# A vision tower with a routed feed-forward: half-row score matmuls, router weights folded into the projections, and an embedding in fp32

**Profiler page.** The page is one execution under the profiler, slowest core; times in us unless marked ns, Lnnn a source line. Parts: engine busy times, 40 slices in busy tenths (PEclk is TensorE's granted clock), DMA queues, the critical chain, the costliest instruction groups (busy, mean ns, idle before and its releaser), DMA issues.

```text
span 2032.6 us, 67165 instructions
## 1 busy us (share of the span) xinstructions
PE 1788.2 (88%) x19494; PEld 1462.2 (72%) x19495; DVE 1610.4 (79%) x4636; ACT 1284.5 (63%) x2724; POOL 1332.5 (66%) x2244
## 2 busy tenths in 40 slices
PE   2479999999999999999999999998711399999998
PEld 2458787878787777778787878776411299988997
DVE  4578999999999999999999999997338666665664
ACT  0157777676767676777777676765222277766765
POOL 4356767676767677676767676763258467776775
PEclk9779999999999999999999999998555599999999
DMA  6022222231222222222222121210044111111110
GB/s 139 22 55 55 66 50 70 48 72 48 69 50 65 55 61 59 57 63 54 65 50 69 48 72 48 69 35 25 10 136 126 48 49 55 56 51 50 52 54 25
DMA packets 129558, 119.51 MB, mean 59 GB/s; under 512 B 11180, under 2 KB 123087, under 8 KB 129365
## 3 DMA queue, kind: packets, MB, share of 16 engines
q1 hardware_dynamic: 117102, 97.36, 20.2%
q0 software_dynamic: 12384, 21.21, 3.0%
HBM read 87.40 MB, written 35.59 MB: 61 GB/s over the span
## 4 chain that ended last, share of the span: by engine, by line
PE 83%; issue 6%; DVE 5%; DMA 2%; POOL 1%; ACT 1%; SPq 1%; POOLq 0%; DVEq 0%; ACTq 0%
PE ps L626 13%; PE ps L1401 9%; PE ps L1417 8%; PE ps L602 8%; PE ps L668 7%; PE ps L734 7%; PE ps L653 7%; PE ps L609 6%; PE ps L693 2%; PE ps L694 2%; PE ps L678 2%; PE ps L775 2%; PE ps L755 2%; PE ps L774 1%; DMA gb<-in_gr_dram 1%
## 5 line engine op out<-in xcount | busy, mean ns | idle before, releaser
L971 DVE TENSOR_REDUCE mx<-ps 128x2 f32<-128x394 f32 x768 | 410.4, 554 | 28.2 <-PE ps L734 27.9
L484 ACT ACTIVATE pt<-ps 128x394 f32<-128x394 f32 x768 | 356.1, 494 | 75.0 <-PE ps L653 69.0
L626 PE MATMUL ps<-wfs,xs 121*128 121x193 f16 x3072 | 307.3, 251 | 14.1 <-DVE xs L925 12.2
L385 POOL TENSOR_TENSOR qks<-qk,qks 128x192 f16<-128x192 f32 x256 | 154.3, 623 | 225.8 <-ACT qks L510 225.8
L626 PEld LDWEIGHTS ps<-wfs,xs 121*128 121x128 f16 x3072 | 271.9, 99 | 25.5 <-issue 14.6
L653 PE MATMUL ps<-q2t,kms 128*128 128x197 f16 x1536 | 247.5, 249 | 9.0 <-ACT pt L484 2.2
L734 PE MATMUL ps<-kms,qt 128*128 128x394 f16 x768 | 237.8, 337 | 4.9 <-DVE mx L971 4.8
L1526 DVE TENSOR_TENSOR hl<-hf,hh 128x512 f16<-128x512 f32 x171 | 119.0, 696 | 154.3 <-ACT hh L1323 154.3
L1401 PE MATMUL ps<-xt,w1s 128*128 128x256 f16 x1710 | 200.6, 276 | 1.8 <-issue 1.8
L602 PE MATMUL ps<-wst,t 128*128 128x384 f16 (+1 forms) x1280 | 190.9, 288 | 5.0 <-DVE rb L977 4.9
L1294 POOL DMA_INDIRECT out_dram<-orow,xr x114 | 146.7, 1287 | 65.1 <-issue 51.6
(11 more groups left out here) (245 smaller groups left out, 4554.5 us busy)
## 6 DMA issues: line engine op xcount, KB each, us to landing
xb<-in_xt_dram SPq DMA_DIRECT2D x64, 741.1 KB
xr<-records SPq DMA_DIRECT2D x57, 196.0 KB, 2.5
hp<-hx SPq DMA_DIRECT2D x64, 96.0 KB
hr<-hp SPq DMA_DIRECT2D x64, 96.0 KB
f<-in_L_ffn_w_dram SPq DMA_DIRECT2D x8, 576.0 KB
wr<-in_wr_dram SPq DMA_DIRECT2D x1, 3630.0 KB
hp<-hx SPq DMA_DIRECT2D x64, 51.0 KB
hr<-hp SPq DMA_DIRECT2D x64, 51.0 KB
```

Source lines behind the costliest of these rows:

```text
L385: pool.tensor_tensor(qks[:, 1 - p, t, HEADS * w:HEADS * (w + 1), 1 + w, :], src[:, w, :, :], hi[:, w, :, :], ALU.subtract).then_inc(S["qk_ ...
L484: act.activation(pt[:, kt, 2 * g:2 * g + 2, :].rearrange("p c n -> p (c n)"), ps[:, 2 + u % 2, 0:2 * TOK], ACT.Exp, scale=HD ** -0.5).then ...
L626: last = pe.matmul(ps[:, 6, t * 256:t * 256 + D + 1], xs[:, a, k, t * P:(t + 1) * P], wfs[:, w, k, :], start=(k == 0 and j == 0), stop=(k ...
L971: dve.tensor_reduce(mx[:, q, 2 * g:2 * g + 2], ps[:, u % 2, 0:2 * TOK].rearrange("p (b n) -> p b n", b=2), AX.X, ALU.max).then_inc(S["s_ma ...
```

**Starting point.**

| what | value |
|---|---|
| median of 3 executions | 2028.04 us (2026.45 to 2033.26) |
| the profiled execution | 2034.42 us, span 2032.6 us |
| TensorE busy, whole span | 1788.2 us (88%) |
| VectorE, ScalarE, GpSimd busy, whole span | 1610.4, 1284.5, 1332.5 us |
| 700 to 900 us: TensorE, weight loads, VectorE, ScalarE, GpSimd busy | 197.89, 157.55, 183.65, 144.82, 140.80 us |
| granted TensorE clock from 700 to 900 us | 1.00 of full speed |
| executions of one per-image line in 222 us (700 to 922) | 11 |
| router's logits, four fp32 matmuls (timeline) | start 706.35, next work starts 707.51 us |
| turning the tokens for the router, four transposes (timeline) | start 717.82, next work starts 718.16 us |
| six fp16 transposes of a head group (timeline) | start 714.28, next work starts 714.55 us |
| ScalarE's square of the pixels, 121x1568 (mean of 11) | 1501 ns |

**Task.**

```python
h = tn @ W + b                                   # patch embedding, tn = layernorm of 16x16 patches with four shifted copies
h = concatenate([cls_tok, h], axis=1)            # 64 images x 197 tokens x 192
# attention: 12 heads of 16, rotary positions
qkv = layernorm(h) @ W_qkv + b_qkv
probs = softmax(rope(q) @ rope(k).T / 4); h2 = h + (probs @ v) @ W_out + b_out
# routed feed-forward on xf = layernorm(h2): 8 experts, one expert per token, capacity 1.25 N / 8
probs = softmax(xf @ switch_w + switch_b); routes = argmax(probs)
out = h2 + prob_max * where(keep, expert(xf), xf)
```

**Modification.** The pixels are multiplied as they arrive, in fp32, with fp32 weights: 16 matmuls for an image in place of 48 in fp16, and neither ScalarE, VectorE nor GpSimd makes a high and a low part. The keys lose their zero padding. Each score matmul contracts 64 rows and reads one half of the partitions; the two halves write to two banks, and one reduction or one exponential evacuates both banks. The router's weights are multiplied with the output projection in the setup, and with the layer-norm's columns of the value projection, so that the logits come with the outputs of `context_out` and `values`; the turning of the tokens and the separate logits matmuls go. The copy of the second queries moves from VectorE to ScalarE, that of the keys goes to VectorE whole. The lists of all four engines are put in a new order. In the diff the setup and the list of GpSimd are left out.

```diff
         qks = sb("qks", [P, 2, 2, 2 * HEADS, 4, HD], F16)
-        kms = sb("kms", [P, 2, 6, 2, 256], F16)
...
-                    for name in ("xs_lo0", "xs_lo1"):
-                        wait(sp, S[name], s)
-                        carried(sp)
+                    wait(sp, S["embed"], 4 * s)
...
                         pool.tensor_tensor(rstd1[:, :], mve[:, 0, :], mhalf[:, :], ALU.pow).then_inc(S["ln1_rstd"], 1)
+                        wait(pool, S["near"], 2 * (a - 1))
+                        carried(pool)
+                        pool.wait_ge(S["ln1_rstd"], a + 1)
+                        carried(pool)
+                        pool.tensor_tensor(std1[:, p, :], mve[:, 0, :], rstd1[:, :], ALU.mult).then_inc(S["ln1_std"], 1)
...
-                def pixels_high():
-                    if embeds(s):
-                        act.wait_ge(S[f"x_in{1 - p}"], 16 * (half + p + 1))
-                        wait(act, S["embed"], 4 * (s + 1))
-                        act.activation(xs[:, 0, :, 0:PATCHES], xb[:, 1 - p, :, 0:PATCHES], ACT.Copy).then_inc(S["xs_hi"], 1)
...
                 def exps(u):
                     if on_c:
-                        g, kt = u // 2, u % 2
-                        act.wait_ge(S["st_ps"], 12 * c + u + 1)
-                        wait(act, S["ctx_ps"], 3 * (c - 1) + g // 2 + 1)
-                        act.activation(pt[:, kt, 2 * g:2 * g + 2, :].rearrange("p c n -> p (c n)"), ps[:, 2 + u % 2, 0:2 * TOK],
-                                       ACT.Exp, scale=HD ** -0.5).then_inc(S["exp"], 1)
+                        act.wait_ge(S["st_ps"], 6 * c + u + 1)
+                        wait(act, S["ctx_ps"], 3 * (c - 1) + u // 2 + 1)
+                        act.activation(pt[:, :, 2 * u:2 * u + 2, :].rearrange("p k c n -> p c k n"),
+                                       ps[:, 2:4, 0:2 * TOK].rearrange("p c (k n) -> p c k n", k=2), ACT.Exp, scale=HD ** -0.5).then_inc(S["exp"], 1)
...
-                def keys(u):
-                    if on_m:
-                        act.wait_ge(S["k_ps"], 2 * m + u + 1)
-                        wait(act, S["st_ps"], 12 * (m - 1))
-                        act.activation(kms[0:64, p, 3 * u:3 * u + 3, 0, 0:TOK], half6[0:64, 0:3, 0:TOK], ACT.Copy).then_inc(S["k_cpa"], 1)
+                def queries2(u):
+                    if on_c:
+                        act.wait_ge(S["q2_ps"], 2 * c + u + 1)
+                        wait(act, S["st_ps"], 6 * c)
+                        act.activation(q2t[:, 3 * u:3 * u + 3, 0:TOK], half7[:, 0:3, 0:TOK], ACT.Copy).then_inc(S["q2_cp"], 1)
...
                 def values():
                     if on_m:
                         act.wait_ge(S["v_ps"], m + 1)
                         wait(act, S["ctx_ps"], 3 * (m - 1))
-                        act.activation(va[:, p, :, :, 0:HD], ps[:, 4, 0:2 * D].rearrange("p (t h r) -> p t h r", t=2, r=HD),
-                                       ACT.Copy).then_inc(S["v_cp"], 1)
+                        both = ps[:, 4, 0:2 * (D + EXPERTS)].rearrange("p (t c) -> p t c", t=2)
+                        act.activation(va[:, p, :, :, 0:HD], both[:, :, EXPERTS:].rearrange("p t (h r) -> p t h r", r=HD), ACT.Copy).then_inc(S["v_cp"], 1)
+                        act.wait_ge(S["ln1_std"], m + 1)
+                        wait(act, S["lga"], m - 1)
+                        for t in range(2):
+                            act.activation(near[:, p, t, :], both[:, t, 0:EXPERTS], ACT.Copy, scale=std1[:, p, t:t + 1]).then_inc(S["near"], 1)
...
                             wait(pe, S["ho"], 2 * (s + 1))
                             wait(pe, S["t1_cp"], s + 1)
-                        if i < 2:
-                            pe.wait_ge(S[f"xs_lo{i}"], s + 2)
+                            pe.wait_ge(S[f"x_in{1 - p}"], 16 * (half + p + 1))
                         for k in range(KT // 2 * half_k, KT // 2 * (half_k + 1)):
-                            for j, (a, w) in enumerate(((0, 0), (0, 1), (1, 0))):
-                                last = pe.matmul(ps[:, 6, t * 256:t * 256 + D + 1], xs[:, a, k, t * P:(t + 1) * P], wfs[:, w, k, :],
-                                                 start=(k == 0 and j == 0), stop=(k == KT - 1 and j == 2))
+                            last = pe.matmul(ps[:, 6, t * 256:t * 256 + D + 1], xb[:, 1 - p, k, t * P:(t + 1) * P], wfs[:, k, :],
+                                             start=(k == 0), stop=(k == KT - 1))
                         last.then_inc(S["embed"], 1)
...
                 def scores_t(u):
                     if on_c:
-                        g, kt = u // 2, u % 2
-                        pe.wait_ge(S["q2_cp"], 2 * c + (1 if g < 3 else 2))
-                        wait(pe, S["exp"], 12 * c + u - 1)
-                        for i in range(2):
-                            last = pe.matmul(ps[:, 2 + u % 2, i * TOK:(i + 1) * TOK], kms[:, 1 - p, g, i, kt * P:(kt + 1) * P],
-                                             q2t[:, g, 0:TOK], start=True, stop=True)
+                        pe.wait_ge(S["q2_cp"], 2 * c + (1 if u < 3 else 2))
+                        wait(pe, S["exp"], 6 * c + u)
+                        for kt in range(2):
+                            for i in range(2):
+                                r = slice(64 * i, 64 * i + 64)
+                                last = pe.matmul(ps[:, 2 + i, kt * TOK:(kt + 1) * TOK], kms[r, 1 - p, u, kt * P:(kt + 1) * P], q2t[r, u, 0:TOK],
+                                                 start=True, stop=True)
                         last.then_inc(S["st_ps"], 1)
...
                     if on_c:
-                        pe.wait_ge(S["exp"], 12 * c + 4 * g + 4)
+                        pe.wait_ge(S["exp"], 6 * c + 2 * g + 2)
                         if g == 0:
                             pe.wait_ge(S["v_cp"], c + 1)
-                            wait(pe, S["h2"], c)
+                            wait(pe, S["lga"], c)
                         else:
...
                         pe.wait_ge(S["cn"], 2 * (c + 1))
                         for t in range(2):
-                            o = ps[:, 5, t * D:(t + 1) * D]
-                            pe.matmul(o, t2[:, 0, t * P:(t + 1) * P], wf32[:, 0, 0:D], start=True, stop=False)
-                            last = pe.matmul(o, t2[0:65, 1, t * P:(t + 1) * P], wf32[0:65, 1, 0:D], start=False, stop=True)
+                            o = ps[:, 5, t * NF:(t + 1) * NF]
+                            pe.matmul(o, t2[:, 0, t * P:(t + 1) * P], wf32[:, 0, :], start=True, stop=False)
+                            last = pe.matmul(o, t2[0:65, 1, t * P:(t + 1) * P], wf32[0:65, 1, :], start=False, stop=True)
...
-                            last = stacked(ps[:, 4, t * D:(t + 1) * D], p, t, 2 * D, D)
+                            last = stacked(ps[:, 4, t * NF:(t + 1) * NF], p, t, W_SW, NF)
                         last.then_inc(S["v_ps"], 1)
...
                 def maxima(u):
                     if on_m:
-                        q, g = u // 6, u % 6
                         pe.wait_ge(S["q_cp"], 2 * m + (1 if u < 3 else 2))
-                        wait(pe, S["s_max"], 12 * m + u - 1)
-                        pe.matmul(ps[:, u % 2, 0:2 * TOK], qt[:, g, q * P:(q + 1) * P], kms[:, p, g, :, 0:TOK], start=True, stop=True).then_inc(S["s_ps"], 1)
+                        wait(pe, S["s_max"], 6 * m + u)
+                        for q in range(2):
+                            for i in range(2):
+                                r = slice(64 * i, 64 * i + 64)
+                                last = pe.matmul(ps[:, i, q * TOK:(q + 1) * TOK], qt[r, u, q * P:(q + 1) * P], kms[r, p, u, 0:TOK], start=True, stop=True)
+                        last.then_inc(S["s_ps"], 1)
...
-                def turned():
+                def prefix():
+
                     if on_d:
-                        pe.wait_ge(S["h2"], d + 1)
-                        pe.wait_ge(S["q2_cp"], 2 * upto(d + 2))
-                        pe.wait_ge(S["t2_cp"], d + 1)
-                        turn_full(rec[:, p, :, :], D).then_inc(S["t3_ps"], 1)
-
-                def logits():
-                    if on_d:
-                        pe.wait_ge(S["t3_cp"], d + 1)
                         pe.wait_ge(S["rope_b"], 2 * upto(d + 4))
                         pe.wait_ge(S["v_cp"], upto(d + 3))
-                        wait(pe, S["route"], 12 * d - 3)
-                        for t in range(2):
-                            o = ps[:, 4, t * EXPERTS:(t + 1) * EXPERTS]
-                            pe.matmul(o, t3[:, 0, t * P:(t + 1) * P], wf32[:, 0, D:NF], start=True, stop=False)
-                            last = pe.matmul(o, t3[0:64, 1, t * P:(t + 1) * P], wf32[0:64, 1, D:NF], start=False, stop=True)
...
-                def pixels_low():
-                    if embeds(s):
-                        dve.wait_ge(S["xs_hi"], s + 2)
-                        wait(dve, S["embed"], 4 * (s + 1) - 1)
-                        at = slice(0, KT // 2)
```

(159 more changed lines are left out.)

87 lines of the change are left out of this document (26 added, 61 removed).

**Predicted.** TensorE, busy 197.9 of 200 us, was taken to set the image stage's time. Its terms summed to -1.8 us an image; with 0.7 us of waits, net -1.1 to -1.3, times 64: -75 us, giving 1952 us, range 1905 to 2012.

**Outcome.** The edit cost 1.2% of the run time.

The changed kernel took 2055.23 us (median of 4, 2054.78 to 2055.82), the kernel before 2030.65 us (median of 4, 2026.45 to 2035.6). The ratio is 1.012 with a 95% interval of 1.0094 to 1.0147: slower by 1.2%, outside the forecast range, on the other side.

A forecast was written before the change was run, and what follows sets the result against it.

The forecast's parts named there:

- the gain of an image: Image stage: net -1.1 to -1.3 us for an image, times 64 images, -75 us.
- Half-row scores 1.7 us less for an image: TensorE's score matmuls: 4.1 us becomes 2.4 if the two halves run side by side, a pair costing some 100 ns.
- The way to the other side that was named: Image stage: half-row matmuls don't overlap, TensorE's sum falls 0.1 us only, waits add about 0.9; about 2075 us; slower 0.09.
- The embedding adds 1.3 us: TensorE's embedding: 48 fp16 matmuls at 4.0 us become 16 fp32 ones at 0.33 us each, 5.3 us an image.
- The router's transposes and matmuls go: TensorE's image step: the router's 0.34 us and 1.16 us disappear.
- Some 0.7 us of waits come back: TensorE's image step: 0.7 us allowed for waiting on evacuations of both banks and a query copy behind ScalarE's 1.5 us square.
- wider outputs: TensorE's image step: wider matmul outputs add 0.1 us.
- one image passes every 20.2 us: Image stage before the change: the pace of an image, read from 222 us holding eleven.

**Why the prediction was wrong.**

**The stage that made the kernel slower was not in the sum at all.** The forecast took the gain of an image 64 times and put the change of everything behind the image stage at nothing, without a reason. But the expert-tile stage, whose code is the same, took 439.7 us in place of 400.9, and the 17.3 us gained ahead of it don't make up for these 38.8. The change took 462 instructions out of TensorE's program ahead of that stage, and the tile loop came to lie at another place: counted from the program's start, it begins 192 instructions past a multiple of 256 in place of 142. At each of the five returns to its head TensorE then waited 6.2 to 6.5 us (from one matmul's start to the next one's) for nothing that the profile shows, and for some 7 us behind it the clock was granted at half. The instruction queue moved 41 blocks of 16384 bytes in 300 us in place of 11. That the place is the cause is shown both ways. With 207 idle instructions that put the loop back to 142, the changed kernel's tile stage took 401.3 us and the kernel 2026.23 us, a ratio of 0.9969 (0.9945 to 0.9993) to the kernel before. With 51 idle instructions that put the loop of the kernel before to 192, its tile stage took 438.0 us and it 2067.38 us, a ratio of 1.0151 (1.0109 to 1.0193).

Why the place matters is argued from counts. The loop has 1601 instructions, 6.25 blocks of 256. From 142 it touches seven blocks (25.55 to 31.81), from 192 it reaches one instruction into an eighth (23.75 to 30.004). The Trainium skill, Runtime: NRT & Kernel Launch, section "Instruction fetch mechanics", says that instructions come in blocks of 16 KiB (256 instructions), that TensorE's memory for them holds 128 KiB, which would be eight blocks, and that a taken branch whose target isn't in the current window of two pages waits for a fetch. The traces agree on the blocks, which are 16384 bytes. On the window they don't: the head of the loop lies six blocks behind the branch, and still four of five returns passed without a wait in the kernel before, where twice no block was fetched for 119 us. That the eighth block is the one too many is a reading of these counts; two placements were run, not the border between them, and what may stand ahead of the program isn't counted.

**"Half-row scores 1.7 us less for an image" failed, and it is the larger part of the miss.** The forecast's 1952 us and the measured 2055 are 103 us apart: 39 of them lie in the tile stage, some 58 ahead of it, where 75 us were forecast and 17.3 came; the rest is the scatter of the kernel before (2028.04 us where the forecast started, 2030.65 in the measurement, 2034.42 in the profiled execution). The overlap that the step rested on is real: four half-row matmuls in two pairs take 0.19 us where four full-row ones take 0.34. What the sum lacked is the price of changing between half-row and full-row work. The twelve groups of an image stand in nine stretches. Coming out of a stretch costs 0.09 us at all nine; going in costs 0.09 behind full-row work, and nothing more behind the matmuls that weight the values, which use 32 columns of the array; and the first fp32 matmul behind a half-row group is slow too. With all score matmuls widened to all rows and everything else kept (this computes other scores), the period went from 20.47 to 20.66 us only: the score lines themselves are 0.90 us shorter with half rows, and the rows around them 0.71 us longer. So the half rows are worth 0.19 us an image, not 1.7. All else together made the period 0.06 us longer than before (20.60 to 20.66), where the forecast had 0.6. The Trainium skill, TensorEngine Tiling (Array Packing), section "Key Properties", states that changing the tiling mode drains TensorE; the 0.09 us agree with it.

**The way to the other side that was named, 2075 us because the half rows don't overlap, isn't what happened.** They overlap, and everything ahead of the tile stage became 17.3 us shorter; the measured 2055 us lie near that number by luck, from another cause. (The terms named for it, 0.1 us less and 0.9 more for each of 64 images, give 2079.)

**"The embedding adds 1.3 us" was right for the matmuls and low for the place they stand at.** Start to start, the embedding takes 4.04 us an image before and 5.66 after, 1.62 more. One of its four groups has full-row fp32 work on both sides and takes 1.32 us, the 0.33 us a matmul that the forecast used. The other three stand behind half-row groups, one of them also ahead of 32-column work, and take 1.42 to 1.51 us. With the score matmuls widened the embedding takes 5.47 us. With fp16 matmuls on a constant in its place the period fell by 1.09 us, to 19.38, and the kernel to 1947.8 us. But the fp16 form needs its conversions. Put back, they made the period 21.95 us, and moved to a later place 26.5 us, both with the conversions on the path of the embedding or of the evacuations. In the order that the change gives the lists, fp32 is the cheaper form by 1.5 us of period or more; an order that carries the conversions as well as the kernel before does was not tried.

**"The router's transposes and matmuls go" held.** The 0.34 and 1.16 us were 1.53 us start to start, and nothing of them is left.

**"Some 0.7 us of waits come back" was met by something else as well.** The remaining rows of TensorE's step (transposes, turns, the prefix) grew by 1.02 us. The trace shows 0.34 us of them as a wait for VectorE's copy of the keys, and 0.32 us go when the score matmuls are widened, so they are the price of going into half-row groups; the last 0.4 us weren't taken apart. This is the account of one image, from each matmul's start to the next one's, averaged over the images 10 to 50, so that waits are in it:

| TensorE, us an image | forecast change | before | after | change |
|---|---|---|---|---|
| embedding | +1.3 | 4.04 | 5.66 | +1.62 |
| the two score lines | -1.7 | 5.05 | 3.72 | -1.33 |
| router's transposes and logits | -1.5 | 1.53 | 0 | -1.53 |
| projections (wider outputs) | +0.1 | 4.04 | 4.13 | +0.09 |
| all other rows (waits allowed) | +0.7 | 5.94 | 6.96 | +1.02 |
| period | -1.1 | 20.60 | 20.47 | -0.13 |

The score lines of the kernel before held 5.05 us where the pace of its timeline gave 4.1. Some 0.3 us of that is the change to the 32-column matmuls, three times an image: a score matmul has 0.26 us ahead of them and 0.17 ahead of other work (703.92 to 704.09). The other 0.7 us are put down to waits, as in a group of four ahead of such matmuls that has 0.69 us where the pace and the change make 0.43:

```profile
702.33 0.33 PE L734 MATMUL ps<-kms,qt 128*128 128x394 f16 x1
702.59 0.88 PE L668 MATMUL ps<-pt,va 128*32 128x197 f32 x16
...
718.16 0.75 PE L653 MATMUL ps<-q2t,kms 128*128 128x197 f16 x4
718.85 0.88 PE L668 MATMUL ps<-pt,va 128*32 128x197 f32 x16
```

They hide behind the modelled ends of the matmuls, in a TensorE that looks 99% busy. The step "one image passes every 20.2 us" had the same blindness, eleven executions in 222 us being 10.8 periods of 20.60. The 17.3 us gained ahead of the tiles are 10.9 from the first image to the last (63 periods), 7.3 behind the last image, and 0.9 lost ahead of the first.

**What to carry to other kernels.**

Look at every stage of the result, those that the edit doesn't touch first. In a kernel with long loops, a change in instruction count moves later loops against the blocks in which instructions are fetched; compare two versions with the loop at the same place, and look for "issue" waits at the loop's head. Count the changes between half-row and full-row work and not only the columns: by the prices measured here, packing half-row matmuls should pay where many stand together, which wasn't run. And take a pace from start to start; a busy share near 99% can hide waits shorter than a matmul's modelled tail.

**What the runs showed of the hardware that was not expected.**

- A loop of 1601 TensorE instructions gave a tile stage of 438.0 and 439.7 us in the two kernels where it begins 192 past a multiple of 256 instructions, and of 399.8 to 401.3 us in the six where it begins 142 or 143 past one, whatever their image stages were. Even there one wait was left (4.3 us before, 4.7 us with the loop moved); why it comes at one of the five returns and not at the others is open.
- The wait costs more than itself. Of the 38.8 us, 26.4 are waiting (30.7 us in place of 4.3). The other 12.4 stand behind the waits, where the clock was granted at half for some 7 us each time (a mean of 0.55 from 1703.50 to 1710.00 us).
- 207 increments of a semaphore in TensorE's program, put into the plan ahead of the tiles, delayed the tile stage by 9.9 us (1598.8 to 1608.7); 51 at the same place didn't (1616.1 and 1616.0).
- Leaving half-row matmuls costs 0.09 us, and so does entering them from full-row work, with fp16 operands and 197 columns; from 32-column matmuls entering costs nothing more. Going from full-row matmuls to the 32-column ones costs 0.09 us as well, in the kernel before too.
